# Signs of the last five strips divided between ScalarE and VectorE, with identity matmuls ahead of TensorE's waits

**Profiler page.** One profiled execution on the slowest core, in us unless ns is written; L12 is line 12 of the kernel. 1 busy time (PEld: TensorE's weight loads), 2 busy tenths in 40 slices (PEclk: granted clock), 3 DMA queues, 4 the chain that ended last, 5 costly groups with the idle time before them and its releaser, 6 DMA issues.

```text
span 1651.7 us, 85696 instructions
## 1 busy us (share of the span) xinstructions
PE 1517.1 (92%) x30892; PEld 1095.6 (66%) x30892; DVE 1202.9 (73%) x3605; ACT 1006.4 (61%) x1925; POOL 614.8 (37%) x926
## 2 busy tenths in 40 slices
PE   6899999889999999999878999999999999999996
PEld 5677777667778878887766656555565655556552
DVE  1566666558888888888748878887787788778772
ACT  1344444334545555555422788888888888888887
POOL 4252222256666666766533222222222222222210
PEclk9899999989999999999999999999999999999996
DMA  4322222144444544454411454555555455555553
GB/s 139 66 45 48 47 47 47 26 125 119 127 126 126 132 130 129 125 134 128 121 51 34 76 93 81 86 87 80 92 80 91 81 86 87 80 92 80 91 83 55
DMA packets 146869, 147.46 MB, mean 89 GB/s; under 512 B 54898, under 2 KB 102258, under 8 KB 146546
## 3 DMA queue, kind: packets, MB, share of 16 engines
q1 hardware_dynamic: 137922, 117.38, 37.6%
q10 hardware_dynamic: 8880, 29.16, 6.1%
HBM read 66.48 MB, written 16.99 MB: 51 GB/s over the span
## 4 chain that ended last, share of the span: by engine, by line
PE 78%; ACT 9%; issue 6%; SPq 2%; DVE 2%; POOL 2%; DMA 1%; ACTq 0%; POOLq 0%; DVEq 0%
PE ps_D L931 10%; PE ps_D L831 8%; PE ps_OT L850 5%; ACT prob L1238 4%; PE ps_AV L950 4%; PE ps_AV L858 4%; PE ps_D L706 3%; PE ps_D L827 3%; ACT prob L1136 3%; PE ps_J L1010 2%; PE ps_J L994 2%; PE ps_OT L1020 2%; PE ps_J L1044 2%; PE ps_OT L784 2%; PE ps_J L1075 2%
## 5 line engine op out<-in xcount | busy, mean ns | idle before, releaser
L1238 ACT ACTIVATE prob<-ps_D 128x1024 bf16<-128x1024 f32 x448 | 459.5, 1028 | 113.3 <-PE ps_D L931 112.8
L1208 ACT ACTIVATE prob<-ps_D 100x512 f32<-100x512 f32 x256 | 139.0, 595 | 101.0 <-PE ps_D L831 100.9
L577 POOL TENSOR_TENSOR tile_a<-q_st,q_mask 128x512 f32<-128x512 f32 x128 | 135.2, 1057 | 145.0 <-PE ps_D L831 141.8
L831 PE MATMUL ps_D<-tile_a,key_patch 64*100 64x128 f32 x2048 | 173.4, 288 | 0.0
L1361 DVE TENSOR_REDUCE top<-ps_D 128x8 f32<-128x512 f32 x128 | 79.5, 684 | 101.0 <-PE ps_D L684 101.0
L1399 DVE TENSOR_REDUCE m_sb<-ps_D 128x4 f32<-128x400 f32 x256 | 134.6, 566 | 23.6 <-PE ps_D L808 23.6
L551 POOL TENSOR_TENSOR rstd_bin<-veps_bin,minus_half 128x2 f32<-128x2 f32 x64 | 44.1, 689 | 263.0 <-DVE veps_bin L1299 263.0
L551 POOL TENSOR_TENSOR rstd_ret<-veps_ret,minus_half 128x2 f32<-128x2 f32 x64 | 47.3, 738 | 238.5 <-DVE veps_ret L1299 238.5
L831 PEld LDWEIGHTS ps_D<-tile_a,key_patch 64*100 64x100 f32 x2048 | 132.9, 166 | 0.0
L827 PE MATMUL ps_D<-mT,key_rows 64*100 64x128 bf16 x1024 | 119.2, 228 | 6.1 <-ACT prob L1208 4.9
L931 PE MATMUL ps_D<-tile_b,w_parts 64*64 64x256 bf16 x2048 | 103.5, 285 | 17.3 <-ACT prob L1238 12.6
(11 more groups left out here) (188 smaller groups left out, 3858.6 us busy)
## 6 DMA issues: line engine op xcount, KB each, us to landing
tile_a<-xg SPq DMA_DIRECT2D x192, 128.0 KB, 4.3
tile_b<-xg SPq DMA_DIRECT2D x192, 128.0 KB, 4.5
key_st<-k_d SPq DMA_DIRECT2D x128, 162.0 KB, 3.1
tile_b<-v_d ACTq DMA_DIRECT2D x128, 120.0 KB
tile_b<-v_d ACTq DMA_DIRECT2D x64, 160.0 KB
w_exp<-experts SPq DMA_DIRECT2D x64, 129.0 KB, 2.3
xT<-in_x SPq DMA_DIRECT2D x32, 256.0 KB
tile_a<-rot SPq DMA_DIRECT2D x256, 16.0 KB
```

Source lines behind the costliest of these rows:

```text
L577: gp.tensor_tensor(q_block[:, par, :].rearrange("c (p h q) -> c p h q", h=NH, q=NQ)[:, own, :, :], q_st[:, par, :].rearrange("c (p a q) -> ...
L831: mm = pe.matmul(s_loc[x][0:NKL, u * P:(u + 1) * P], key_patch[rows_of(x), par, at * NKL:(at + 1) * NKL], q_block[rows_of(x), par, at * P: ...
L1208: act.activation(prob1[0:NKL, 2 * g + x, :], s_loc[x][0:NKL, :], ACT.Exp).then_inc(T2["exp_done"], 1)
L1238: act.activation(sgn[:, k % 4, :], unit(k, par)[:, :], ACT.Sign).then_inc(BN["sign"], 1)
```

**Starting point.**

- time, median of 3 runs: 1658.48 us (1657.36 to 1661.16)
- the profiled execution's own time: 1653.48 us
- its span: 1651.7 us
- busy: TensorE, VectorE, ScalarE, GpSimd: 92%, 73%, 61%, 37%
- granted clock of TensorE, mean: 0.978 of full speed
- TensorE's share of the chain that ended last: 78%
- ScalarE signs (L1238): 448 of 1028 ns
- VectorE signs (L1514): 64 of 1225 ns
- TensorE idle before `weights` (L931), for ScalarE's sign: 23.7 us over 2048 + 2048 matmuls

**Reference program.**

```python
gate = bin_gate(sigmoid(einsum('hbi,ei->hbe', xh, proj_w) + proj_b))   # 1 where over 0.5, else 0
w    = einsum('hbe,heio->hbio', gate, weight)                          # 64 x 64 weights for each token
y    = einsum('hbi,hbio->hbo', sign(xh), sign(w)) * scale
```

**Change tried.** In strips 60 to 63 the units 1, 3 and 5 go to VectorE, in strip 59 the units 1 and 5; ScalarE keeps the others. `clip(3)` stands in VectorE's program ahead of the multiply by `scale`, `clip(5)` ahead of `xg`. In strips 60 to 63 each call of `signed` also runs two matmuls of the identity by itself (fp32, 128x128, into the bank J1, free by then) before its wait. The counts of the waits follow, and `reduce` waits for both units of a pair where they come from different engines. Every earlier strip is as it was.

```diff
+        def by_vector(q):
+            if not isinstance(q, int) or q < NSTRIP - 5:
+                return (1,)
+            return (1, 5) if q == NSTRIP - 5 else (1, 3, 5)
+
+        def clips(q, k):
+            if not isinstance(q, int):
+                return q + 1
+            return sum(len(by_vector(x)) for x in range(q)) + sum(u <= k for u in by_vector(q))
+
+        def signs(q, k):
+            if not isinstance(q, int):
+                return q * 7 + (k if k else 1)
+            return q * 8 + k + 1 - clips(q, k)
...
                 def signed(q, k):
-                    if k == 1:
-                        pe.wait_ge(BN["clip"], times(q + 1))
+                    if isinstance(q, int) and q >= NSTRIP - 4:
+                        for _ in range(2):
+                            pe.matmul(bank["J1"][:, 0:P], ident[:, :], ident[:, :], start=True, stop=True)
+                    if k in by_vector(q):
+                        pe.wait_ge(BN["clip"], times(clips(q, k)))
                     else:
-                        pe.wait_ge(BN["sign"], times(q * 7 + (k if k else 1)))
+                        pe.wait_ge(BN["sign"], times(signs(q, k)))
 
                 def reduce(q, pair):
                     if pair == 0:
                         signed(q, 0)
+                    if pair and 2 * pair + 1 in by_vector(q):
+                        signed(q, 2 * pair)
                     signed(q, 2 * pair + 1)
...
                 def sign(k):
+                    if k in by_vector(q):
+                        return
...
+                def clip(k):
+                    dve.wait_ge(BN["w_ps"], times(q * 8 + k + 1))
+                    dve.wait_ge(BN["y_part"], times(q * 4 + k // 2 - 1))
+                    dve.tensor_scalar(sgn[:, k % 4, :], unit(k, par)[:, :], -TINY, TINY, ALU.max, ALU.min).then_inc(BN["clip"], 1)
+
                 if q is not None:
-                    dve.wait_ge(BN["w_ps"], times(q * 8 + 2))
-                    dve.wait_ge(BN["y_part"], times(q * 4 - 1))
-                    dve.tensor_scalar(sgn[:, 1, :], unit(1, par)[:, :], -TINY, TINY, ALU.max, ALU.min).then_inc(BN["clip"], 1)
+                    clip(1)
...
+                if q is not None and 3 in by_vector(q):
+                    clip(3)
                 if p is not None:
                     dve.wait_ge(BN["y_ps"], times(p + 1))
...
+                if q is not None and 5 in by_vector(q):
+                    clip(5)
                 if g is not None:
                     dve.wait_ge(BN["x_ps"], times(g + 1))
```

More of the change, by code:

```diff
@@ L949, in reduce @@
                             cg = 2 * (k % 2) + oh
-                            mm = pe.matmul(bank["AV"][32 * cg:32 * (cg + 1), :].rearrange("o (x t) -> o x t", x=2), lane_sum[:, int(k == 1), :],
+                            mm = pe.matmul(bank["AV"][32 * cg:32 * (cg + 1), :].rearrange("o (x t) -> o x t", x=2), lane_sum[:, int(k in by_vector(q)), :],
                                            sgn[:, k % 4, :].rearrange("r (x h t) -> r h x t", x=2, h=2)[:, oh, :, :], start=k < 2, stop=k >= 6)
```

**Outcome.** The edit cost 1.0% of the run time.

The changed kernel takes 1675.76 us (median of 4 runs, 1673.92 to 1676.87), the kernel before 1657.92 us (median of 4, 1655.67 to 1661.16). The estimated ratio is 1.0102 with a 95% interval of 1.0066 to 1.0137 (the two medians divided give 1.0108): about 1% slower, 17.8 us by the medians, 10.9 to 22.7 us by the interval.

What follows compares the result with a forecast made beforehand. TensorE was to bound the last four strips: 25.9 us of fillers plus 19.3 of useful work, 45.2 against 39.4, 5.8 longer; plus 1.5 for slow clock and waits, less 0.3, gives 7 us, 1658.5 to 1665.5 us, range 1659 to 1670.

Steps and rivals of the forecast that it cites:

- The cause of the loss, and its direction: Strips 60 to 63: with the identity matmuls TensorE becomes the limit, 45.2 us against 39.4 before; chance of slower 0.74.
- the price of a filler: Strips 60 to 63: one identity matmul costs about 0.227 us, so 114 of them take 25.9 us of TensorE.
- The allowance for waits and the slow first turn: Last four strips: 1.5 us added for the first turn's slow clock and for waits that no filler covers.
- useful work: TensorE's weights, reduces, small sums, spreads, transposes and gates in strips 60 to 63 at full speed: about 19.3 us.
- The division as a gain at no cost: From about 1600 us on: dividing the signs takes ScalarE's limit away; no cost was counted for it.
- ScalarE's limit: From 1630 to 1634 us ScalarE was busy 3.90 of 4.00 us while TensorE waited for its signs.
- strip 59's share: Dividing the signs in strip 59 should bring nothing.
- Calls that wait for nothing: Strips 60 to 63: reduce asks again for signs already seen, so fillers there only lengthen TensorE's stream.
- The other side it allowed for: Fillers fit almost wholly into waits, each of the last two turns falls some 2 us: 1654.5 us; chance of faster 0.14.

**Why the prediction was right and wrong.**

**The cause of the loss, and its direction: right.** The prediction said that the identity matmuls make TensorE's own stream the limit of the last four strips. In the profile the stretch from the first weights of strip 60 to the last reduce grew from 39.4 to 55.4 us (each stretch named here is read from one profile), and 32.0 us of the 55.4 are identity matmuls on the chain that ended last. With the identity matmuls taken out alone, the stretch fell back to 41.3 us and the kernel took 1658.12 us beside 1656.83 for the kernel before; with the identity matmuls alone, and the signs as they were, the stretch was 50.5 us and the time 1667.99. Over the kernel before, that is 1.9 us of stretch and 1.3 of time without them, 11.1 and 11.2 with them alone. The main cause of the measured 17.8 us is these 114 matmuls.

**The size: wrong, by the price of a filler.** The prediction forecast 7 us (1665.5 us); the stretch was meant to come out at 46.7 us and was 55.4, so 8.7 us were missing. The term that failed was the price of the fillers, as the identity matmuls are called, 114 x 0.227 = 25.9 us, taken from nine identity matmuls that stood behind one another early in the kernel. There the loads of the identity run under the matmuls: 18 of 192 ns, 3.5 us in all, started within 1.9 us. Weight loads of these nine in the kernel before, view by source:

```profile
L762 PEld LDWEIGHTS ps_AV<-ident x18: 186/192/192, 30.1 to 32.0; 128*128 128x128 f32 x18
```

In the last strips the fillers stand in blocks of two or four, most of them behind weights or a reduce, and there a block has a fixed part as well: a block of two took 0.64 us and a block of four 1.09, which is 0.225 us for each matmul and 0.19 us for each block. On the chain the fillers made 32.0 us, 6.1 more than forecast. That there is a fixed part was shown with one matmul a block instead of two, where blocks took 0.42 us and not half of 0.64. That it comes from the block's first load is how I read the loads' own times: behind weights the load of 0.19 us ended 0.12 us after the matmuls ahead, behind the spread 0.08 us before they ended, and there the block of two took 0.45 us. With one bf16 matmul of 512 columns in place of each identity matmul, 0.215 us each where the identity took 0.225, and whose load is 98 ns and not 192, the fixed part fell to 0.11 us, blocks of two took 0.54 us and the stretch was 5.2 us shorter. The price of one more matmul was right, 0.225 us measured; the 0.227 doesn't follow exactly from the early row, where 2.0 us over nine matmuls are 0.222 and over the 17 steps between 18 instructions 0.235 a matmul.

The fixed part could have been read before the change. Chain of waits of the kernel before, turn 64 (L1044 comes behind a reduce, L1062 behind the spread; each is 256 fp32 columns in all):

```profile
1592.22 0.63 PE ps_J L1044 x2
...
1593.28 0.45 PE ps_OT L1062 x4
```

The same columns cost 0.18 us more behind the tiles of a reduce. After the change the fillers show the same pair of numbers: 0.64 us behind weights, 0.45 us behind the spread (at 1634.16 and 1641.89 in the chain of the changed kernel).

**The allowance for waits and the slow first turn: too small.** The prediction took 19.3 us of useful work (its own terms add up to 19.0) and 1.5 us for the rest. The chain has 20.5 and 2.8 us, 2.5 us more. The clock of the first turn was granted at 0.62 of full speed from 1615 to 1617 us and at 0.52 from 1617 to 1619, and the first weights took 0.92 us for 16 instructions where the later ones took 0.34 for eight. The largest wait, 2.6 us, was for VectorE's clip of unit 3 in the turn of strip 60. Chain of waits, kernel after:

```profile
1623.23 1.24 DVE prob L1539
1624.47 0.14 issue
1624.60 0.41 PE ps_D L949 x8
```

**The division as a gain at no cost: wrong on ScalarE's limit, open on strip 59.** The prediction said that dividing the signs takes ScalarE's limit away, and counted no cost for it. With the division alone the stretch was 1.9 us longer than before, mostly because the clip of unit 3 stood behind the gates and statistics on VectorE and held up weights, spread and the input DMAs of a later strip: with that clip moved ahead of the gates the stretch was 39.7 us, against 39.4 before. So ScalarE's load, 3.90 of 4.00 us busy in one window, was not what set this stretch. Before, the chain waited 5.15 us for five signs of ScalarE and 2.48 for two clips of VectorE; with the division and the early clip, 3.09 us for three signs and 4.83 for four clips. Two signs of 1.03 us gave way to two clips of 1.24, and the DMA of 5.3 us stood in both chains. The prediction also said that strip 59's share should bring nothing. What it does by itself wasn't tried.

**Calls that wait for nothing: right.** The prediction said that reduce asks again for signs already seen and that fillers there only lengthen the stream. With the fillers left out of those calls the stretch was 41.8 us, 13.5 us shorter, and the clock still 1.00.

**The other side it allowed for: not seen.** The prediction gave a chance to fillers that fit into waits and, with full clock and shared signs, shorten the last turns, to 1654.5 us. Even with the fillers of reduce left out and the clock at 1.00, the stretch was 41.8 us, longer than the 39.4 before and no shorter than the 41.3 with the same division and no filler.

**What the stretch leaves open.** It accounts for 16.0 us, less 0.3 us behind the last reduce. The medians differ by 17.8 us, whose interval is 10.9 to 22.7 us. The 2 us between lie inside it, and I can't assign them.

**What to carry to other kernels.**

A matmul that only keeps the clock up has to fit into a wait in which TensorE would have stood idle anyway. Price it in the place where it will stand, block by block, with the load that its neighbours don't hide (0.19 us a block behind weights here, nothing behind the spread), and not from a run of the same matmuls back to back. A helper that waits is often called where nothing is waited for any more; work put into the helper is paid at every such call, so count the calls before the waits. And where two profiles are compared for a change at the end of a kernel, measure from an event just before the change acts.

**What the runs showed of the hardware that I had not expected.**

The same program reached its last strips at very different times. The stretch started at 1605.35 us in the profile of the kernel with bf16 fillers and at 1617.61 us in that of the kernel with one identity matmul for each wait instead of two, though the program ahead of it is the same in both, and 22 runs of the kernel before spread from 1648.78 to 1667.01 us. Part of such a difference shows where the last three layers start. Busy time by stretch, kernel before and then kernel after:

```profile
870.00:875.00 5.00, 3.69 (x23) 2.49 (x22) 3.55 (x12) 1.63 (x4) 0.73 (x2) 1.00 0.09 26
875.00:880.00 5.00, 3.87 (x26) 2.92 (x25) 4.24 (x15) 1.19 (x3) 1.50 (x2) 1.00 0.12 33
```

```profile
870.00:875.00 5.00, 3.40 (x12) 2.55 (x13) 3.98 (x13) 0.66 (x2) 1.31 (x3) 0.64 0.10 30
875.00:880.00 5.00, 3.69 (x12) 2.30 (x12) 0.88 (x5) 1.15 (x3) 1.16 (x2) 0.50 0.00 2
```

Timeline, the first transposes of these layers, kernel before and then kernel after (in brackets TensorE's idle time ahead of them, us):

```profile
869.38 0.41 PE L973 MATMUL ps_T<-ident,xn_fg 128*128 128x128 f32 x2 [0.69 <-DVE xn_fg L1311]
871.60 0.66 PE L996 MATMUL ps_T<-ident,xn_fg 128*128 128x128 f32 x2 [2.46 <-DVE xn_fg L1336]
```

In the second profile TensorE had idled 2.46 us before them, in the first 0.69 us; then its clock was granted at 0.64 and 0.50 of full speed, and `xg` of turn 64 was 7.7 us later. No edit touches this place. It is a difference of single executions, and what decides it was not tried.
